# Graph attention with layer norm on one core: thirteen mirrored tiles turned by DMA instead of twelve, and the first high copy behind each of them moved from GpSimd to ScalarE

## The diff under test

Unit 6 joins the queued units, so its X tile is turned by DMA. A unit directly behind a queued one that is not queued itself and has split parts (`follows`) has the first half of its DH copied by ScalarE, behind its exponentials, instead of by GpSimd. Units 5, 7, 9, 12, 14, 18, 20, 23, 25, 27, 29, 31 and 33 are such. Unit 4 was `late` in the kernel before (its low X product came one step later), because unit 6 was turned by TensorE; with unit 6 queued it is not.

```diff
--- before.py
+++ after.py
@@ -179,7 +179,7 @@
         class Unit:
             pass
 
-        QUEUED = (4, 8, 11, 13, 17, 19, 22, 24, 26, 28, 30, 32)
+        QUEUED = (4, 6, 8, 11, 13, 17, 19, 22, 24, 26, 28, 30, 32)
         places = [(a, k) for a in range(NB) for k in range(a + 1) if (a, k) != (NB - 2, NB - 2)]
         places.append((NB - 2, NB - 2))
         units = []
@@ -191,8 +191,9 @@
             t.pair = k < a
             t.split = a >= 2 and (a, k) != places[-1]
             t.d = sum(o.split for o in units)
-            t.highA = g in QUEUED
-            t.dA = sum(o.highA for o in units)
+            t.follows = t.split and g - 1 in QUEUED and g not in QUEUED
+            t.highA = (1,) if g in QUEUED else (0,) if t.follows else ()
+            t.dA = sum(len(o.highA) for o in units)
             t.dP = 2 * t.d - t.dA
             t.q = sum(o.pair for o in units)
             t.queued = g in QUEUED
@@ -430,15 +431,15 @@
                     pool.wait_ge(s_aggD, t.g - 1)
                 for h in range(2):
                     part = slice(2 * h, 2 * h + 2)
-                    if h == 0 or not t.highA:
+                    if h not in t.highA:
                         pool.wait_ge(s_mD, 2 * t.g + h + 1)
                         nc.gpsimd.tensor_copy(DH[t.d % 2][:, part, :], M[slot(t.tileD)][:, part, :]).then_inc(s_HDP, 1)
                     if t.queued and h == 0:
                         low_queued(t, 0)
-                    if h == 1 and t.highA:
+                    if h in t.highA:
                         pool.wait_ge(s_HDA, t.dA + 1)
                     else:
-                        pool.wait_ge(s_HDP, t.dP + h + 1)
+                        pool.wait_ge(s_HDP, t.dP + (h if not t.highA else 0) + 1)
                     nc.gpsimd.tensor_tensor(DL[t.d % 2][:, part, :], M[slot(t.tileD)][:, part, :],
                                             DH[t.d % 2][:, part, :], ALU.subtract).then_inc(s_LD, 1)
                     if t.queued and h == 1:
@@ -554,11 +555,11 @@
                 act.wait_ge(s_mX, 2 * t.q + h + 1)
                 nc.scalar.activation(XSH[:, part, :], M[slot(t.tileX)][:, part, :], ACT.Copy).then_inc(s_XSH, 1)
 
-            def high_D(t):
-                part = slice(2, C)
+            def high_D(t, h):
+                part = slice(2 * h, 2 * h + 2)
                 if t.d >= 2:
                     act.wait_ge(s_aggD, t.g - 1)
-                act.wait_ge(s_mD, 2 * t.g + 2)
+                act.wait_ge(s_mD, 2 * t.g + h + 1)
                 nc.scalar.activation(DH[t.d % 2][:, part, :], M[slot(t.tileD)][:, part, :], ACT.Copy).then_inc(s_HDA, 1)
 
             def mean(J):
@@ -596,13 +597,15 @@
                         exponentials(t, 1)
                         if FINISH[g] < LATE:
                             variance(FINISH[g])
+                    if t.follows and h == 1:
+                        high_D(t, 0)
                     if t.queued and h == 1:
                         high_queued(t, 0)
                     if p1 is not None and p1.turned:
                         high_X(p1, h)
                     if t.queued and h == 1:
                         high_queued(t, 1)
-                        high_D(t)
+                        high_D(t, 1)
                     if g in PREP and g > 1 and h == 0:
                         J = PREP[g]
                         operand(J, TZ[:, 0, :])
@@ -1036,10 +1039,10 @@
                     pe.wait_ge(s_acc, previous_close(t).addD + 1)
                 for c in range(C):
                     m = C * t.k + c
-                    if c == 2 and t.highA:
+                    if c % 2 == 0 and c // 2 in t.highA:
                         pe.wait_ge(s_HDA, t.dA + 1)
                     elif c % 2 == 0:
-                        pe.wait_ge(s_HDP, t.dP + c // 2 + 1)
+                        pe.wait_ge(s_HDP, t.dP + (c // 2 if not t.highA else 0) + 1)
                     nc.tensor.matmul(accD[:, :], vH[:, m, :], DH[t.d % 2][:, c, :], start=t.opens and c == 0,
                                      stop=False)
                     nc.tensor.matmul(accD[:, :], vL[:, m, :], DH[t.d % 2][:, c, :], start=False, stop=False)
```

## The computation

```python
y = norm(x, axis=-1, keepdims=True)
A = x @ x.T / (y @ y.T)              # cosines: a symmetric 4096 x 4096 matrix
A = tanh(A * b / 8) * 8
A = exp(A) * adj                     # adj is not symmetric
A = A / sum(A, axis=-1, keepdims=True)
h = (A @ x) @ W.T + bias
out = layernorm(x + h, axis=-1)      # eps 1e-5
```

## The kernel as it stood

| | before |
|---|---|
| time, median of 3 | 329.14 us (329.08 to 329.64) |
| profiled execution: time / span of the core | 330.48 us / 328.8 us |
| TensorE (PE) busy | 315.9 us, 96% |
| GpSimd (POOL) busy | 277.6 us, 84% |
| ScalarE (ACT) busy | 256.2 us, 78% |
| VectorE (DVE) busy | 248.9 us, 76% |
| granted TensorE clock | 1.00 |
| chain that ended last | PE 50%, POOL 23%, DVE 9%, ACT 6%, issue 5%, DMA 4% |

### One profiled run, no edit

One profiled execution on the slowest core, in us unless ns is written; L12 is line 12 of the kernel. 1 busy time (PEld: TensorE's weight loads), 2 busy tenths in 40 slices (PEclk: granted clock), 3 DMA queues, 4 the chain that ended last, 5 costly groups with the idle time before them and its releaser, 6 DMA issues.

```text
span 328.8 us, 4800 instructions
## 1 busy us (share of the span) xinstructions
PE 315.9 (96%) x1626; PEld 169.4 (52%) x1626; DVE 248.9 (76%) x391; ACT 256.2 (78%) x428; POOL 277.6 (84%) x200
## 2 busy tenths in 40 slices
PE   6979999999999999999999999989999999999994
PEld 5535545555555445545555455444545455464564
DVE  4799986679647876479769378696677778888786
ACT  6757969667876978687869669787968769787695
POOL 2371189989999999999999999999999978979845
PEclk9999999999999999999999999999999999999999
DMA  6999973799379559999569998699999999655007
GB/s 182 394 415 416 402 285 66 187 419 383 67 196 422 150 107 400 238 400 360 171 127 410 211 376 320 157 324 305 288 331 286 365 287 358 152 196 106 3 3 254
DMA packets 63480, 86.43 MB, mean 263 GB/s; under 512 B 51552, under 2 KB 52320, under 8 KB 55264
## 3 DMA queue, kind: packets, MB, share of 16 engines
q1 hardware_dynamic: 63312, 86.06, 80.0%
q10 hardware_dynamic: 144, 0.07, 0.1%
HBM read 71.43 MB, written 2.10 MB: 224 GB/s over the span
## 4 chain that ended last, share of the span: by engine, by line
PE 50%; POOL 23%; DVE 9%; ACT 6%; issue 5%; DMA 4%; SPq 2%; POOLq 0%; DVEq 0%; ACTq 0%
PE S L994 14%; POOL DL L442 12%; PE accX L1070 5%; PE accX L1069 5%; PE accD L1051 5%; POOL DH L435 5%; PE accD L1043 5%; PE TZ L1016 5%; PE accD L1045 5%; PE accX L1080 4%; DMA M<-in_adj 4%; DVE M L805 4%; POOL XSL L425 4%; ACT S L538 2%; ACT S L540 2%
## 5 line engine op out<-in xcount | busy, mean ns | idle before, releaser
L442 POOL TENSOR_TENSOR DL<-M,DH 128x1024 f16<-128x1024 f32 x64 | 135.9, 2133 | 3.2
L538 ACT ACTIVATE S<-S,scale 128x1024 f32<-128x1024 f32 x72 | 78.5, 1090 | 51.1 <-PE S L994 48.9
L796 DVE SCALAR_TENSOR_TENSOR M<-S,M 128x1024 f32<-128x1024 f32 x56 | 68.3, 1219 | 47.2 <-ACT S L540 47.0
L805 DVE SCALAR_TENSOR_TENSOR M<-S,M 128x1024 f32<-128x1024 f32 x72 | 87.6, 1216 | 12.2 <-ACT S L540 12.1
L540 ACT ACTIVATE S<-S 128x1024 f32<-128x1024 f32 x72 | 72.6, 1008 | 2.3
L435 POOL CAST DH<-M 128x1024 f16<-128x1024 f32 x52 | 54.0, 1038 | 13.2 <-DVE M L805 13.0
L994 PE MATMUL S<-xhi 128*128 128x512 f16 x140 | 53.2, 380 | 3.0 <-DVE M L805 2.9
L425 POOL TENSOR_TENSOR XSL<-M,XSH 128x1024 f16<-128x1024 f32 x24 | 51.3, 2139 | 3.4 <-ACT XSH L555 3.3
L994 PE MATMUL S<-xlo,xhi 128*128 128x512 f16 x140 | 53.1, 379 | 0.0
L994 PE MATMUL S<-xhi,xlo 128*128 128x512 f16 x140 | 53.1, 379 | 0.0
L1043 PE MATMUL accD<-DH,vH 128*128 128x512 f16 x128 | 48.6, 379 | 1.9 <-POOL DH L435 1.9
(11 more groups left out here) (137 smaller groups left out, 357.9 us busy)
## 6 DMA issues: line engine op xcount, KB each, us to landing
M<-in_adj SPq DMA_DIRECT2D x64, 1024.0 KB, 8.6
xrow<-in_x SPq DMA_DIRECT2D x8, 256.0 KB, 9.2
xT<-in_xt SPq DMA_DIRECT2D x8, 256.0 KB, 9.3
out<-xrow SPq DMA_DIRECT2D x7, 256.0 KB, 2.1
XH<-XSH SPq DMA_TRANSPOSE x12, 5.2
XL<-XSL SPq DMA_TRANSPOSE x12, 4.3
out<-xrow SPq DMA_DIRECT2D x3, 64.0 KB, 1.9
wrow<-in_wt SPq DMA_DIRECT2D x1, 64.0 KB, 3.7
```

Source lines behind the costliest of these rows:

```text
L442: nc.gpsimd.tensor_tensor(DL[t.d % 2][:, part, :], M[slot(t.tileD)][:, part, :], DH[t.d % 2][:, part, :], ALU.subtract).then_inc(s_LD, 1)
L538: nc.scalar.activation(half, half, ACT.Tanh, scale=scale[:, :]).then_inc(s_tanh, 1)
L796: nc.vector.scalar_tensor_tensor(tile, S[:, part, :], PSCALE, tile, ALU.mult, ALU.mult) \
L805: nc.vector.scalar_tensor_tensor(tile, S[:, part, :], PSCALE, tile, ALU.mult, ALU.mult) \
```

## Forecast, written ahead of the run

TensorE and GpSimd were taken to bound the kernel in turn. From 329.1 us, 1.8 us by 123 us and 1.0 us in 180 to 219 us came off, 2.8 in all: 326.3 us, range 324.5 to 328.9.

## Measured

Change in run time: -0.82%.

The changed kernel takes 326.41 us (median of 4 runs, 326.06 to 326.94) against 329.11 us before (4 runs): ratio 0.9918, 95% interval 0.9904 to 0.9932, or 2.7 us faster. Its profiled execution took 326.94 us with a span of 325.2 us.

The account below looks back on a forecast made before the run.

Parts of the forecast that it names:

- the two stretches in which the gain comes: Up to 123 us of the trace, about 1.8 us won; from 180 to 219 us, about 1.0 us won.
- the first stretch: Up to 123 us: about 1.8 us from shorter TensorE and VectorE work for unit 6 and two DH copies off GpSimd.
- the ceiling: Whole kernel: at most 4.7 us won, 2.1 of transposes plus TensorE holes of 0.76, 0.68 and 1.20 us.
- holes in three stretches: TensorE idle 0.76 us in 60 to 80 us, 0.68 in 100 to 123, 1.20 in 200 to 219; GpSimd 92 to 99% busy.
- the bill: GpSimd, units 4 to 9: 4.28 us of subtractions added, four copies (4.16 us) removed; relief counts only behind unit 8.
- 16 transposes are at most 2.1 us: Unit 6 on TensorE: 16 transposes fewer at 0.131 us each save at most 2.1 us.
- ScalarE's thirteen more copies cost nothing: ScalarE, at most 87% busy in four stretches, takes thirteen DH copies more; nothing put down for it.
- The way to slower: Unit 6's products: TensorE waits for second-half DL, then transposed XL, losing 2 + 2 us; near 331 us; slower 0.12.

## Looking back

### Why the prediction was right

The forecast was 326.3 us (324.5 to 328.9), the measured time 326.41 us. The sum was right, and so were the two stretches in which the gain comes; the share of the two parts was not. That the first stretch came to the 1.8 us forecast for it is luck, as its parts were others than those forecast.

**The main cause is the copies that went from GpSimd to ScalarE.** With them alone, and the tile of unit 6 left to TensorE, the kernel took 326.90 us against 329.19 us, 2.3 us of the whole change's 2.7. GpSimd makes every DL and most DH and was late three times with a DH copy for which TensorE stood still, in the products of units 5, 12 and 23. TensorE is otherwise nearly full, and what a hole cost was not made up later. The mileposts (the starts of VectorE's first masked D tile of each unit, with two traces set equal at unit 1) show it: with these copies on ScalarE they come 0.66 us earlier behind unit 5, another 0.63 us behind unit 12 and 1.15 us behind unit 23.

**Unit 6's turn by DMA is worth about 0.5 us by the traces, and only with copies moved too; the times are too coarse to show it.** Alone it made the trace 0.8 us longer; the time was 329.92 us against 329.19 us, which the spread of the runs does not separate. It takes 16 transposes from TensorE and hands GpSimd two subtractions of 2.14 us for one copy of 1.04 us saved. Its rests up to unit 12, of 1.08 and 0.75 us in the kernel before, took up most of these 3.2 us, and 0.85 us came out there: TensorE's wait for DH in the products of unit 12 grew from 0.47 to 1.34 us, and smaller ones appeared in between.

Point by point:

- *"GpSimd and TensorE bound the kernel in turn; the ceiling is what TensorE saves and its holes in three stretches."* Right as a bound: 2.7 us of 4.7 came. The three long waits for a DH copy of GpSimd went, the chain of waits lost its 23% of GpSimd, and from unit 25 on nothing was won. But the holes between 60 and 80 us did not close; they grew from 0.76 to 1.36 us.
- *"In units 4 to 9 the bill on GpSimd is level, so its relief counts only behind unit 8."* The bill was right: with the copies of units 5, 7 and 9 alone beside unit 6's turn, the gain up to unit 9 held (1.16 us, of which the copies alone have 0.67) and the time was 327.54 us. The conclusion was not. Work has to be counted up to each wait, not summed over a stretch: the copy of unit 5 comes ahead of unit 6's new subtractions and filled the hole at unit 5, worth 0.66 us.
- *"16 transposes are at most 2.1 us."* The size was too high and the arrival too hopeful. Eight transposes pass in 0.87 us in the chain of the kernel before ("218.98 0.87 PE TZ L1016 x8"), so 16 are 1.74 us. Two thirds or more came back as new holes: TensorE stood 0.22 us for GpSimd's DL, 0.38 us without a recorded cause, right behind unit 7's first mask, and 0.76 us for the second. That is 1.36 us, against 0.22 us in the same step with the copies alone; 1.74 less 1.14 leaves 0.6 us, and the mileposts show 0.5. The prediction left out what moved with unit 6: unit 4's low X product, four matmuls of 0.86 us, now comes in front of unit 7's cosines instead of behind them, and unit 7's first mask came 0.85 us later than with the copies alone. No run keeps that product behind, so what this would give back is not shown.
- *"1.8 us by 123 us, 1.0 us in 180 to 219 us."* Measured 1.81 us at unit 14 and 1.17 us between units 18 and 25. But the first figure was made of the wrong parts: unit 6's lighter TensorE and VectorE and two followers' copies behind unit 8 were meant, and it is 1.3 us of copies, half of that at unit 5, and 0.5 us of unit 6. Nor did the wait in unit 12's products need a copy near it: with unit 6's turn and the copies of units 5, 7 and 9 alone it was gone too (1.76 us won at unit 14). Unit 9's copy lies behind GpSimd's last rest ahead of unit 12; in a stretch without rest a copy counts if it lies ahead of the wait.
- *"ScalarE's thirteen more copies cost nothing."* No cost is seen up to unit 23. At units 31 and 33 they cost some 0.15 us by the mileposts, since there ScalarE's copy stands behind a variance; with the five last copies left on GpSimd this was gone and the kernel took 325.97 us, no longer than the whole change.
- *The way to slower, 2 + 2 us of waiting in unit 6's products.* It happened in kind, not in size: the wait for the second DL was 0.22 us, and TensorE never stood still for the transposed XL. Where unit 6's turn did lose time, without the copies, it lost it six units later.

The Trainium skill, page "Perfetto Trace Analysis", section "Optimizing Scalar/DVE Operations", says of VectorE that handing some of its work to ScalarE may make sense where VectorE is saturated. No run here moves work off VectorE; for GpSimd the same step paid although it was busy for only 84% of the span, because what counts is whether it is late at a wait.

### What to carry to other kernels

When one engine is nearly full, list its holes and what ended each; an offload is worth the holes that lie behind it before the lightened engine next comes to rest, and nothing beyond the last hole. Moving work off the full engine pays only if the engine that takes it up has slack until its own next deadline, so test such a pair of moves apart: here one part alone won 2.3 us and the other alone nothing. Look also at what else a switch moves: queueing unit 6 put four matmuls ahead of work that other engines were waiting for. Mileposts on an engine whose instructions are all recorded, set to zero ahead of the change, read differences of a few tenths of a microsecond that a handful of timings cannot.

### What the runs showed of the hardware

- Executions of programs that are the same up to unit 4 differ by up to 1.8 us at unit 1; a difference of two spans holds that too. In the five traces other than that of the kernel before, VectorE's mask of unit 1 waited 0.85 to 1.27 us there for a load of adj.
- On the same 128x1024 tile in fp32 GpSimd's copy to fp16 took 1.04 us and its subtraction of an fp16 tile 2.13 us, while ScalarE's copy took 1.05 us. The Trainium skill, page "GPSIMD Engine Reference", section "Engine selection", says that GpSimd is about twice as slow as VectorE for operations with two inputs and roughly at line rate with one. No run here has the same operation at the same size on both engines; GpSimd's own two rows stand 2.05 to 1, and its copy took as long as ScalarE's.
- With twelve turned tiles on the queue the median landing of the high half was 5.2 and 5.6 us in two traces, with thirteen 5.9 to 6.5 us in four; the low half stayed at 4.3 us in all.
